# FFN inside a recurrence: rows transposed by DMA into two buffers, and the up projection with the weights as the stationary operand

## The diff under test

The rows of a tile and of a slot are turned by a transposing DMA on SyncE's queue, the former from qp to io, the latter from memory straight into one of two x_t buffers. In the up projection the weights are stationary, in blocks of at most 128 columns, and the 128 token rows move, so the hidden block comes out already turned; gate and up halves are computed one after the other, each with a semaphore of its own. Silu and product go to the bank ps_h, from which the two float16 parts of the hidden block are taken. The turns on TensorE and their copies on ScalarE are gone.

```diff
+IOW = 16 * -(-ROW // 16)
...
+JOB_OF = []
 for n in range(1, TILES + 1):
+    JOB_OF += [JOBS0[n] + 2 + x for x in range(X_AT[n])]
     JOBS0.append(JOBS0[n] + 2 + X_AT[n])
+JOB_OF += [JOBS0[TILES + 1] + x for x in range(SLOTS - XFIRST)]
...
-        hid = sb("hid", [P, H])
+        hid = sb("hid", [P, len(HK), P])
         ht = sb("ht", [P, 2, len(HK), P], F16)
-        io = sb("io", [P, GM, ROW])
-        x_in = sb("x_in", [P, N])
+        io = sb("io", [P, GM, IOW])
         res = sb("res", [P, N])
-        x_t = sb("x_t", [P, 2, NC, P], F16)
+        x_t = [sb(f"x_t{i}", [P, 2 * NC, P], F16) for i in range(2)]
         y = sb("y", [P, N])
         ident = sb("ident", [P, P])
-        ident16 = sb("ident16", [P, P], F16)
...
-        ps_g = pb("ps_g", [P, 512])
-        ps_u = pb("ps_u", [P, 512])
-        ps_t = pb("ps_t", [P, len(HK), P])
+        ps_g = pb("ps_g", [P, len(HK), P])
+        ps_u = pb("ps_u", [P, len(HK), P])
+        ps_h = pb("ps_h", [P, len(HK), P])
         ps_y = pb("ps_y", [P, N])
         ps_l = pb("ps_l", [P, 512])
-        ps_x = pb("ps_x", [P, 2 * NC, P], F16)
...
+                slot = pos.xjobs(x)
+                if slot >= 2:
+                    sp.wait_ge(s["up_mm"], JOB_OF[slot - 2] + 1)
+                sp.dma_start_transpose(x_t[slot % 2][:], xs[bass.ds(row, P), 0:N].bitcast(F16)).then_inc(
+                    s[f"x_t_in{slot % 2}"], 16)
...
+            def rows_of_state(pos):
+
+                g = group_of(pos.tile - 1)
+                j = pos.tile - 1 - FIRST_OF[g]
+                sp.wait_ge(s["qp_rdy"], pos.tiles(STEPS))
+                if g and j == 0:
+                    sp.wait_ge(s["sent1"], 16 * FIRST_OF[g])
+                    sp.wait_ge(s["sent2"], 16 * FIRST_OF[g])
+                sp.dma_start_transpose(io[:, j, 0:N].bitcast(F16).rearrange("p (c n) -> p c n", n=P),
+                                       qp[:].rearrange("p a k t -> p (a k t)")).then_inc(s["rows_rdy"], 16)
...
+                if ffn:
+                    rows_of_state(pos)
...
             def gate_of(pos, j):
 
-                act.wait_ge(s["up_mm"], pos.jobs(j) + 1)
-                act.activation(hid[:], ps_g[:, 0:H], ACT.Silu, scale=1.0 / (SW * SX)).then_inc(s["sg_rdy"], 1)
+                act.wait_ge(s["gate_mm"], pos.jobs(j) + 1)
+                act.activation(hid[:], ps_g[:], ACT.Silu, scale=1.0 / (SW * SX)).then_inc(s["sg_rdy"], 1)
...
             def hidden_lead(pos, j):
-                act.wait_ge(s["ht_mm"], pos.jobs(j) + 1)
-                act.activation(ht[:, 0], ps_t[:], ACT.Copy).then_inc(s["hth_rdy"], 1)
+                act.wait_ge(s["h_rdy"], pos.jobs(j) + 1)
+                if pos.jobs(j) > 0:
+                    act.wait_ge(s["y_mm"], pos.jobs(j))
+                act.activation(ht[:, 0], ps_h[:], ACT.Copy).then_inc(s["hth_rdy"], 1)
...
-            def rows_of(pos):
-                g = group_of(pos.tile - 1)
-                j = pos.tile - 1 - FIRST_OF[g]
-                act.wait_ge(s["rows_mm"], pos.tiles(1))
-
-                if g and j == 0:
-                    act.wait_ge(s["sent1"], 16 * FIRST_OF[g])
-                    act.wait_ge(s["sent2"], 16 * FIRST_OF[g])
-                act.activation(io[:, j, 0:N].bitcast(F16), ps_x[:].rearrange("p a b -> p (a b)"),
-                               ACT.Copy).then_inc(s["rows_rdy"], 1)
-
-            def expert_x(pos, x):
-                act.wait_ge(s["xt_mm"], pos.xjobs(x, 1, 1))
-                act.activation(x_t[:].rearrange("p a b c -> p (a b) c"), ps_x[:], ACT.Copy).then_inc(s["x_t_rdy"], 1)
...
+                            if ffn and st == 0:
+                                act.wait_ge(s["rows_rdy"], pos.tiles(16))
...
             def hidden(pos, j):
                 dve.wait_ge(s["sg_rdy"], pos.jobs(j) + 1)
-                stt(hid[:], ps_u[:, 0:H], SH / (SW * SX), hid[:], ALU.mult, ALU.mult).then_inc(s["h_rdy"], 1)
+                dve.wait_ge(s["up_mm"], pos.jobs(j) + 1)
+                if pos.jobs(j) > 0:
+                    dve.wait_ge(s["hts_rdy"], pos.jobs(j))
+                stt(ps_h[:], ps_u[:], SH / (SW * SX), hid[:], ALU.mult, ALU.mult).then_inc(s["h_rdy"], 1)
 
             def hidden_rest(pos, j):
                 dve.wait_ge(s["hth_rdy"], pos.jobs(j) + 1)
-                tt(ht[:, 1], ps_t[:], ht[:, 0], ALU.subtract).then_inc(s["hts_rdy"], 1)
+                tt(ht[:, 1], ps_h[:], ht[:, 0], ALU.subtract).then_inc(s["hts_rdy"], 1)
...
             def up_of(pos, j, x, weights):
-                for k in range(NC):
-                    for a, b in PAIRS:
-                        for half, ps in enumerate((ps_g, ps_u)):
-                            last = mm(ps[:, 0:H], x[:, a, k], weights(P, b, (2 * k + half) * H, H),
-                                      start=k == 0 and a == b, stop=k == NC - 1 and a == 1)
-                last.then_inc(s["up_mm"], 1)
-
-            def turn_of(pos, j):
-                pe.wait_ge(s["h_rdy"], pos.jobs(j) + 1)
-                for k, (h0, hn) in enumerate(HK):
-                    last = pe.transpose(ps_t[0:hn, k], hid[:, h0:h0 + hn], ident[:])
-                last.then_inc(s["ht_mm"], 1)
+
+                if pos.jobs(j) > 0:
+                    pe.wait_ge(s["h_rdy"], pos.jobs(j))
+                for half, (ps, done) in enumerate(((ps_g, s["gate_mm"]), (ps_u, s["up_mm"]))):
+                    for c, (h0, hn) in enumerate(HK):
+                        for k in range(NC):
+                            for a, b in PAIRS:
+                                last = mm(ps[0:hn, c], weights(P, b, (2 * k + half) * H + h0, hn), x[:, a, k],
+                                          start=k == a == b == 0, stop=k == NC - 1 and a == 1)
+                    last.then_inc(done, 1)
...
-            def rows_turn(pos):
-                for a in range(2):
-                    for k in range(NC):
-                        last = pe.transpose(ps_x[:, a * NC + k], qp[:, a, k], ident16[:])
-                last.then_inc(s["rows_mm"], 1)
-
-            def expert_turn(pos, x):
-                pe.wait_ge(s["x_in_rdy"], pos.xjobs(x, 16, 16))
-                for c in range(2 * NC):
-                    last = pe.transpose(ps_x[:, c], x_in[:, 0:N].bitcast(F16)[:, c * P:(c + 1) * P], ident16[:])
-                last.then_inc(s["xt_mm"], 1)
+            def expert_up(pos, x, j, e):
+                slot = pos.xjobs(x)
+                pe.wait_ge(s[f"x_t_in{slot % 2}"], 16 * (slot // 2 + 1))
+                up_of(pos, j, x_t[slot % 2][:].rearrange("p (a b) c -> p a b c", a=2), expert(e))
...
                     if ffn and i == 1:
-                        rows_turn(pos)
                         if before:
                             pe.wait_ge(s["y_rdy"], pos.xjobs(-1))
                             down_of(pos, -1, expert(e[-1]))
-                        turn_of(pos, 0)
                     if ffn and i == 2:
                         up_of(pos, 1, qp, shared(1))
                     if ffn and i == 3:
-                        if experts:
-                            pe.wait_ge(s["rows_rdy"], pos.tiles(1))
-                            expert_turn(pos, 0)
                         if before:
                             pe.wait_ge(s["y_rdy"], pos.xjobs(0))
                         down_of(pos, 0, shared(0), final=False)
-                        turn_of(pos, 1)
                     if routed and i == 3:
                         ranks(group_of(pos.tile - 1))
                     if experts and i == 4:
-                        pe.wait_ge(s["x_t_rdy"], pos.xjobs(0, 1, 1))
-                        up_of(pos, 2, x_t, expert(e[0]))
-                    if experts and i == 5:
-                        expert_turn(pos, 1)
+                        expert_up(pos, 0, 2, e[0])
                     if ffn and i == 5:
                         down_of(pos, 1, shared(1), first=False)
-                    if experts and i == 5:
-                        turn_of(pos, 2)
                     if experts and i == 6:
-                        pe.wait_ge(s["x_t_rdy"], pos.xjobs(1, 1, 1))
-                        up_of(pos, 3, x_t, expert(e[1]))
+                        expert_up(pos, 1, 3, e[1])
                     if experts and i == 7:
                         pe.wait_ge(s["res_rdy"], pos.tiles(1))
                         down_of(pos, 2, expert(e[0]))
-                        turn_of(pos, 3)
...
-            def tail_part(pos, e, final=False):
+            def tail_part(pos, e):
 
                 for x in range(2):
-                    pe.wait_ge(s["x_t_rdy"], pos.xjobs(x, 1, 1))
-                    up_of(pos, x, x_t, expert(e[x]))
-                    if not (final and x == 1):
-                        expert_turn(pos, x + 1)
+                    expert_up(pos, x, x, e[x])
                     pe.wait_ge(s["y_rdy"], pos.xjobs(x - 1))
                     down_of(pos, x - 1, expert(e[x - 1]))
-                    turn_of(pos, x)
```

(75 more changed lines are left out.)

## What the kernel has to compute

```python
def deriv(q, p, drive):
    i_couple = tanh(q) @ coupling.T
    dq = q - q ** 3 / 3.0 - p + drive + i_couple + bias
    dp = 0.08 * (q + 0.7 - 0.8 * p)
# 64 steps, one after the other; q after each step is a row of xf
yg = xf @ shared_gw.T
y, g = split(yg, 2)
shared = silu(g) * y @ shared_dw.T
scores = sigmoid(xf @ gate_w.T)
topk_idx = top_k(scores + gate_bias, 2)        # w: their scores, normalised
for e in range(8):
    g_e, u_e = split(xf @ up_w[e].T, 2)
    h = silu(g_e) * u_e
    out = out + h @ down_w[e].T * we[:, None]
return x + shared + out
```

## Baseline

| | before |
|---|---|
| time, median of 3 runs | 1486.73 us (1484.21 to 1492.04) |
| profiled execution: time, span | 1484.95 us, 1483.1 us |
| TensorE matmul busy | 1290.5 us (87%) |
| VectorE, ScalarE, GpSimd busy | 1039.3, 730.8, 827.0 us |
| TensorE busy, 0 to 300 us | 199.64 us |
| TensorE busy, 480 to 1180 us | 674.15 of 700 us |
| TensorE busy, 1180 us to the end | 257.18 of 303.10 us |
| granted TensorE clock, 480 to 1180 us | 0.99 of full speed |
| TensorE idle before the turn of the hidden block (L1036), released by VectorE | 26.5 us |
| TensorE idle before the turn of a slot's rows (L1062), released by DMA | 30.0 us |
| one load of a slot's rows, issue to landing | 2.7 us (median of 72) |
| one indirect add of a result, issue to landing | 4.9 us (median of 72) |

### Its profile

How to read it: one execution, slowest core, us unless ns; L and a number is a source line. 1 busy time by engine, 2 the same in 40 slices (tenths; PEclk the granted TensorE clock), 3 DMA queues, 4 the chain that set the end, 5 groups by cost and what they waited for, 6 DMA issues and landing times.

```text
span 1483.1 us, 47286 instructions
## 1 busy us (share of the span) xinstructions
PE 1290.5 (87%) x18500; PEld 944.1 (64%) x18500; DVE 1039.3 (70%) x2636; ACT 730.8 (49%) x1764; POOL 827.0 (56%) x1010
## 2 busy tenths in 40 slices
PE   4776667786999999999999999999999999788885
PEld 3555545564777667766776677667776776454553
DVE  6888987778777977797779777977787776211111
ACT  5767644443555455545554555545544554232332
POOL 6777766555556665556555755575657653421122
PEclk9987888998999999999999999999999999899998
DMA  4444441101222222223222422232223222544343
GB/s 146 124 126 129 125 130 39 30 24 59 66 52 52 74 73 52 52 55 95 52 52 52 109 52 52 52 110 52 52 52 98 54 51 52 170 68 72 57 72 50
DMA packets 80104, 108.87 MB, mean 73 GB/s; under 512 B 28240, under 2 KB 37840, under 8 KB 79888
## 3 DMA queue, kind: packets, MB, share of 16 engines
q1 hardware_dynamic: 63760, 67.77, 16.7%
q0 software_dynamic: 16128, 38.09, 13.0%
HBM read 58.82 MB, written 47.00 MB: 71 GB/s over the span
## 4 chain that ended last, share of the span: by engine, by line
PE 55%; DVE 16%; DMA 8%; issue 8%; ACT 6%; POOL 5%; SPq 2%; POOLq 0%; DVEq 0%; ACTq 0%
PE ps_y L1043 11%; PE ps_g L1029 11%; PE ps_u L1029 11%; PE ps_rk L1005 6%; PE ps_rk L1010 6%; PE ps_rk L1006 6%; DMA result<-y,tok 4%; DMA x_in<-expert_rows 3%; POOL expert_rows L484 2%; PE ps_t L1036 2%; PE ps_x L1062 2%; DVE tanh L716 1%; DVE th L766 1%; DVE q L741 1%; POOL vel L456 1%
## 5 line engine op out<-in xcount | busy, mean ns | idle before, releaser
L1005 PE MATMUL ps_rk<-th,cw 128*128 128x64 f16 x4096 | 290.6, 197 | 114.1 <-ACT th L550 103.4
L1005 PEld LDWEIGHTS ps_rk<-th,cw 128*128 128x128 f16 x4096 | 272.1, 101 | 129.4 <-ACT th L550 107.2
L1043 PE MATMUL ps_y<-w,ht 128*128 (+3 forms) x1224 | 298.4, 390 | 2.2 <-DVE ht L911 2.2
L1006 PE MATMUL ps_rk<-th,cw 128*128 128x64 f16 x4096 | 290.8, 197 | 0.0
L1006 PEld LDWEIGHTS ps_rk<-th,cw 128*128 128x128 f16 x4096 | 265.4, 101 | 6.8
L548 ACT ACTIVATE tanh<-q 128x256 f32<-128x256 f32 x257 | 99.4, 387 | 340.0 <-DVE q L741 214.2
L467 POOL TENSOR_TENSOR p<-p,vel 128x256 f32<-128x256 f32 x192 | 143.1, 746 | 218.4 <-ACT vel L556 138.2
L1029 PE MATMUL ps_g<-w,x_t 128*128 x864 | 260.8, 315 | 2.6 <-ACT x_t L599 2.4
L1029 PE MATMUL ps_u<-w,x_t 128*128 x864 | 260.6, 314 | 0.0
L456 POOL TENSOR_TENSOR vel<-q,p 128x256 f32<-128x256 f32 x256 | 225.2, 880 | 62.3 <-DVE q L741 46.2
L1029 PE MATMUL ps_g<-w,qp 128*128 128x352 f16 x768 | 237.5, 322 | 0.0
(11 more groups left out here) (154 smaller groups left out, 2371.8 us busy)
## 6 DMA issues: line engine op xcount, KB each, us to landing
x_in<-expert_rows SPq DMA_DIRECT2D x72, 256.0 KB, 2.7
result<-res SPq DMA_DIRECT2D x33, 256.0 KB, 3.6
drv<-in_drive SPq DMA_DIRECT2D x64, 128.0 KB, 2.1
res<-in_rows SPq DMA_DIRECT2D x32, 256.0 KB, 2.9
x_in<-in_up SPq DMA_DIRECT2D x20, 256.0 KB, 2.7
y<-in_up SPq DMA_DIRECT2D x20, 256.0 KB, 2.8
x_t<-in_up SPq DMA_DIRECT2D x10, 256.0 KB
x_in<-in_down SPq DMA_DIRECT2D x10, 256.0 KB, 2.6
```

The source lines that it names most:

```text
L1005: mm(ps_rk[:, o], lo, th[:, 0, k], start=o == k == 0, stop=False)
L1006: mm(ps_rk[:, o], hi, th[:, 0, k], start=False, stop=False)
L1043: last = mm(ps_y[:], ht[0:hn, a, k], weights(hn, b, UP + k * N, N), start=first and k == 0 and a == b, stop=final and k == len(HK) - 1 and ...
```

## Timing with the edit

Change in run time: +8.6%.

The changed kernel takes 1617.79 us (median; 1614.13 to 1620.04) where the kernel before takes 1489.38 us beside it: 1.0863 times as long, 95% interval 1.082 to 1.0907. The forecast was 1422 us, in a range of 1385 to 1560. The profiled execution took 1614.13 us, with a span of 1612.4 us.

What follows compares the result with a forecast made beforehand. TensorE was taken to bound tiles with slots, and a cycle of add, row load, turn and down projection the 24-slot tail. Savings of 21 us in tiles and 43 us in the tail, together 64 us, gave 1422 us, range 1385 to 1560.

Steps and rivals of the forecast that it cites:

- eight matmuls of 128 columns in 0.45 us, so an up projection takes 4.0 us, 0.45 us more a job: Up projection, every job: 72 matmuls of 128 columns at 0.056 us each, 4.0 us against 3.58 us before.
- the forecast gain of 0.9 us: TensorE, a tile with four jobs and two slots: 0.9 us less work, 21 us over 24 tiles.
- a way to end slower, at about 1650 us: Tiles: transfers of 12 us or more, or run-time weight loads slower than every 0.056 us; about 1650 us, slower 0.31.
- the 6 us assumed: Transposing DMA: at most 6 us, an assumption no profile row priced, against 3.35 us for the plain load.
- 3 x 0.45 us: TensorE, a tile with two slots: turns of eight 128-column blocks removed, 0.45 us once per tile and once per slot.
- The tile's term: TensorE, a tile with four jobs and two slots: 4 x 0.33 + 3 x 0.45 - 4 x 0.45 = 0.9 us saved.
- 0.33 us saved on the turn: TensorE, every job: the turn of the hidden block is removed, saving 0.33 us.
- the saving in the tail, 43 us: After the last tile, 24 slots: no turn before the down projection, rows a job earlier; 1.8 us a slot, 43 us.
- 8.2 us a slot: Tail, before the change: pace per slot, from one round of two slots taking 16.4 us.
- 6.4: Tail, after the change: 6.4 us a slot, an add of about 4.7 us plus some 1.7 us of scaling and issue.

## Review

### Why the prediction was wrong

**The main cause.** The kernel became 8.6% slower because TensorE's sequencer, and no longer its array, paces the routed experts' up projections. Their weights lie at a run-time address, and each block of weights needs a register operation ahead of it. With 352 moving weight columns there were 16 of them per projection, hidden behind 24 matmuls of 0.149 us. With the weights stationary in blocks of 128 columns there are 48, behind 72 matmuls of 0.056 us, and the projection takes 6.03 us in the median. With the same matmuls at a fixed weight address (expert 0's for every slot) the projection takes 3.97 us and the kernel 1515.1 us instead of 1617.8 us: 103 of the 128 us.

**The step that failed** is the term "eight matmuls of 128 columns in 0.45 us, so an up projection takes 4.0 us, 0.45 us more a job". It was right for the shared expert (3.97 us), whose address is known when the kernel is built; the row that it was read from, the turn of eight 128-column blocks, has operands at fixed addresses too. It was carried over to the 72 slots, where it should have been 6.0 us: 2.6 us a job more than the 3.43 us of before, not 0.45. For a tile with two slots that alone turns the forecast gain of 0.9 us into a loss of about 3.4 us; a tile without routing lost 4.4 us (36.7 to 41.1), the second cost below included. The forecast did name weight loads at a run-time address as a way to end slower, at about 1650 us, but gave slower a chance of only 0.31; its price came from late transfers (TensorE waiting 8 us a tile for three in series), and these did not happen: the transfer landed in 4.3 us. That the sign of being wrong was named is to its credit; that 1650 us lies near the 1618 us measured is luck.

**A second cost of short matmuls was not seen at all.** When the sequencer reaches the load of the slots' expert numbers behind the shared up projection, 17 matmuls are still to start on the array, before and after the change. At 0.149 us apiece that is a lead of 2.5 us, which covered the load; at 0.056 us apiece it is 0.93 us, and the array stood still 1.5 to 1.7 us in most tiles. The load with its register operations had grown too, from 1.63 to 2.6 us in the median; it grew in the tiles in which the slot's transposing DMA was issued just ahead of it. In the tile in which the load stayed at 0.76 us (1.62 us with the register operations) the standstill was still about 0.7 us, so the short lead is one part of this cost and the longer load the other; that the transposing DMA causes the longer load is not shown. With the load alone moved behind nine matmuls of 512 columns the kernel took 1581.1 us, 37 us less.

**A third cost was read over in the diff, and it comes with the transposing DMA.** The state's transposing DMA waits for the end of the recurrence of a tile, and it stood in SyncE's queue before the weight loads of the first tiles, which until then could be issued ahead of that point. ScalarE waited 22.1 us for them. With the transposing DMA issued after the first stage's loads the kernel took 1595.0 us, 23 us less.

**What was right.** The transposing DMA takes 4.3 us from memory and 3.5 us from one on-chip buffer to another, within the 6 us assumed, and its half of the change is a gain: with the transposing DMAs alone, and the old up projection, the kernel took 1455.4 us, 2.0% less than before. A tile without routing then takes 35.3 instead of 36.7 us, which is the 3 x 0.45 us that the forecast gave for the turns of rows. The tile's term was also sound where its premises held: with all three costs undone (weights at a fixed address, the transposing DMA behind the weight loads, the register load behind long matmuls) such a tile takes 36.0 us, 0.7 us less than before where 0.9 was forecast. So the stationary weights cost time even then: 0.7 us a tile more than the transposing DMAs alone, and the forecast's own prices say it too, 0.45 us more for the up projection against 0.33 us saved on the turn. The transposing DMAs alone with the weight loads first were not run.

**What was too large** is the saving in the tail, 43 us. Its starting point, 8.2 us a slot, came from a single round of two slots; the last 20 slots took 7.9 us each before. With all three undone the part from the last tile of the recurrence on takes 257.3 instead of 275.7 us, 18.4 us less: about 7.0 us a slot, not 6.4. TensorE still waits there for rows (20.5 us in 12 waits, where it was 23.9 us in 11 before), because SyncE issues each slot's rows only after the tags of an earlier one, which wait for an add; and a single load can stretch to 6.6 us. In the changed kernel none of this showed: a slot took 8.3 us, of which TensorE was busy nearly all, with 5.8 us for the up and 1.9 us for the down projection.

The three edits' effects add up to the whole loss and more: in ratios to the kernel before, 1.0863 less 0.068 (fixed weight address), 0.012 (transposing DMA behind the weight loads) and 0.023 (register load later) is 0.983, and all three at once measured 0.9801 (0.978 to 0.9822).

### What to carry to other kernels

Before an operand at a run-time address is cut into smaller pieces, count the sequencer's own instructions per matmul (the register operations on the line in the trace), not only columns: 48 of them among 72 matmuls of 0.056 us cost 2 us a projection. The sequencer's lead was a number of matmuls, the same before and after, so shorter matmuls also shorten the time in which a register load behind them is hidden (2.5 us before, 0.93 us after); place such loads behind long matmuls. And a DMA that waits for a late event, put at the head of an in-order queue, holds back every load behind it.

### What the runs showed of the hardware

A weight load at a run-time address is not slow in itself: with a third of the addresses at run time the second half of a projection in the tail ran at full pace (2.0 us for 36 matmuls, 12 of them with weights at a run-time address) and the first lost 0.36 us. What costs time are the register operations once the sequencer has no lead: in the steady state 24 addresses in 2.99 us, 0.125 us from one to the next, though each operation is shown with 46 ns. What fills the rest of the 0.125 us, beyond the weight loads and matmuls between them, was not isolated.

Streams of 128-column matmuls, each with its own weights, ran at 0.056 us apiece over 72 in a row, in the stretch of the 22 tiles, whose granted clock is 1.00 of full speed. The Trainium skill, page "TensorE: Matmul & The Clock Gate", section "Back-to-back issue gap", gives about 81 ns for such a stream and 56 ns for an isolated one; the shared projections do not bear that out, and the slots' 83 ns, which come near it, fell to 56 ns when only the address was fixed.

A transposing DMA of 256 KB from memory landed 4.3 us after its issue, a plain one 2.7 us, and it held SyncE's queue for 1.27 us against 0.33 us. The Trainium skill, page "Advanced Engine Details and Errata", section "X-Bar Transpose (TRN2)", calls transposing DMAs as fast as regular ones; at this size the trace shows them slower.

The load into registers took 0.77 us (median over the tiles with slots) before and when it was moved, 1.71 us behind the short matmuls, and 1.10 us with the transposing DMAs and the old up projection. In the changed kernel it took 1.6 to 1.9 us in the 16 tiles in which SyncE began to issue the slot's transposing DMA just ahead of it and 0.7 to 1.1 us in the other six, so it goes with that DMA and not with the length of the matmuls alone; what makes it longer stays open.
